# A ternary feed-forward as a pipeline over three groups of tiles, with normalisation and scaling on ScalarE

### What is the reference?

```python
def _layernorm(x, axis=-1, eps=1e-05):
    m = jnp.mean(x, axis=axis, keepdims=True)
    v = jnp.var(x, axis=axis, keepdims=True)
    return (x - m) / jnp.sqrt(v + eps)

def _L0_ffn_ref(x, packed_weight, weight_scale, bias):
    ...
    w = (enc.astype(jnp.float32) - 1.0).reshape(OUT_F, IN_F) * weight_scale
    act_scale = 127.0 / jnp.maximum(jnp.max(jnp.abs(x), axis=-1, keepdims=True), 1e-05)
    x_dq = jnp.clip(jnp.round(x * act_scale), -128.0, 127.0) / act_scale
    return jnp.einsum('bsi,oi->bso', x_dq, w) + bias

...
x = x + _L0_ffn_ref(_layernorm(x, axis=-1), L0_ffn_packed_weight, L0_ffn_weight_scale, L0_ffn_bias)
```

### Which lines change?

The loops of VectorE and ScalarE lead by two groups instead of one. A turn n now does the statistics, the offset (minus mean times reciprocal deviation) and the scales of group n + 2, the rounding of group n + 1, and the residual of group n. The normalisation (rstd times x plus offset) and the scaling become ScalarE activations with a scale and a bias for each row. The loops of TensorE and GpSimd stay as they are.

```diff
@@ -1703,7 +1703,7 @@
     X, ps = env["X"], env["ps"]
     stats = sb("stats", [P, 2, QUAD, 6])
     moments = sb("moments", [P, 2, QUAD, 2])
-    lnvar, rstd = sb("lnvar", [P, 2, QUAD]), sb("rstd", [P, 2, QUAD])
+    lnvar, rstd, offset = (sb(n, [P, 2, QUAD]) for n in ("lnvar", "rstd", "offset"))
     xn = [sb(f"xn{u}", [P, QUAD, P]) for u in range(2)]
     amax, inv, scale, back = (sb(n, [P, 2, QUAD]) for n in ("amax", "inv", "scale", "back"))
     xs = [sb(f"xs{u}", [P, QUAD, P]) for u in range(2)]
@@ -1713,7 +1713,9 @@
     bias, wscale, loaded = env["tern_bias"], env["tern_wscale"], env["tern_loaded"]
     stats_ready, moments_ready = sem("stats_ready"), sem("moments_ready")
     lnvar_ready, rstd_ready = sem("lnvar_ready"), sem("rstd_ready")
-    quant_step = sem("quant_step")
+    offset_ready, xn_ready = sem("offset_ready"), sem("xn_ready")
+    amax_step = sem("amax_step")
+    scale_ready, xs_ready = sem("scale_ready"), sem("xs_ready")
     xq_ready = sem("xq_ready")
     back_ready = sem("back_ready")
     xb_ready = sem("xb_ready")
@@ -1743,75 +1745,110 @@
         def _(act):
             act.preload_act_table_set(ACT_SET_EXP)
 
+            def evacuate(b, w, live):
+                if live(b):
+                    act.wait_ge(turned, b + 1)
+                    nc.scalar.activation(xqT[w][:, :, :], ps[:, w, 0:2 * P].bitcast(BF16)
+                                         .rearrange("p (t d) -> p t d", t=QUAD), ACT.Copy).then_inc(xqT_ready, 1)
+
+            def deviation(b, w, live):
+                if live(b):
+                    act.wait_ge(moments_ready, b + 1)
+                    nc.scalar.activation(lnvar[:, w, :], moments[:, w, :, 1], ACT.Ln,
+                                         bias=env["eps"][:, :]).then_inc(lnvar_ready, 1)
+                    act.wait_ge(lnvar_ready, b + 1)
+                    nc.scalar.activation(rstd[:, w, :], lnvar[:, w, :], ACT.Exp, scale=-0.5).then_inc(rstd_ready, 1)
+
+            def norm(b, w, live):
+                if live(b):
+                    act.wait_ge(offset_ready, b + 1)
+                    q = quad_of(X, b)
+                    for t in range(QUAD):
+                        last = nc.scalar.activation(xn[w][:, t, :], q[:, t, :], ACT.Identity,
+                                                    bias=offset[:, w, t:t + 1], scale=rstd[:, w, t:t + 1])
+                    last.then_inc(xn_ready, 1)
+
+            def scaled(b, w, live):
+                if live(b):
+                    act.wait_ge(scale_ready, b + 1)
+                    wait(act, xq_ready, b - 1)
+                    for t in range(QUAD):
+                        last = nc.scalar.activation(xs[w][:, t, :], xn[w][:, t, :], ACT.Identity,
+                                                    bias=env["magic"][:, :], scale=scale[:, w, t:t + 1])
+                    last.then_inc(xs_ready, 1)
+
             def step(n, u, live):
                 v = 1 - u
-                if live(n):
-                    act.wait_ge(turned, n + 1)
-                    nc.scalar.activation(xqT[u][:, :, :], ps[:, u, 0:2 * P].bitcast(BF16)
-                                         .rearrange("p (t d) -> p t d", t=QUAD), ACT.Copy).then_inc(xqT_ready, 1)
-                b = n + 1
-                if live(b):
-                    act.wait_ge(moments_ready, b + 1)
-                    nc.scalar.activation(lnvar[:, v, :], moments[:, v, :, 1], ACT.Ln,
-                                         bias=env["eps"][:, :]).then_inc(lnvar_ready, 1)
-                    act.wait_ge(lnvar_ready, b + 1)
-                    nc.scalar.activation(rstd[:, v, :], lnvar[:, v, :], ACT.Exp, scale=-0.5).then_inc(rstd_ready, 1)
-            sequence_loop(act, NQ, 1, 0, step)
+                deviation(n + 2, u, live)
+                norm(n + 2, u, live)
+                evacuate(n + 1, v, live)
+                scaled(n + 2, u, live)
+            sequence_loop(act, NQ, 2, 0, step)
 
         @block.vector
         def _(dve):
             dve.wait_ge(loaded, 32)
 
+            def statistics(b, w, live):
+                if live(b):
+                    q = quad_of(X, b)
+                    for t in range(QUAD):
+                        last = nc.vector.bn_stats(stats[:, w, t, :], q[:, t, :])
+                    last.then_inc(stats_ready, 1)
+
+            def aggregate(b, w, live):
+                if live(b):
+                    wait_alone(dve, env, stats_ready, b + 1)
+                    for t in range(QUAD):
+                        last = nc.vector.bn_aggr(moments[:, w, t, :], stats[:, w, t, :])
+                    last.then_inc(moments_ready, 1)
+
+            def quantised(b, w, live):
+                if live(b):
+                    dve.wait_ge(xs_ready, b + 1)
+                    wait(dve, turned, b - 1)
+                    nc.vector.tensor_scalar(xq[w][:, :, :], xs[w][:, :, :], MAGIC, 127.0, ALU.subtract,
+                                            ALU.min).then_inc(xq_ready, 1)
+
+            def offsets(b, w, live):
+                if live(b):
+                    dve.wait_ge(rstd_ready, b + 1)
+                    nc.vector.scalar_tensor_tensor(offset[:, w, :], moments[:, w, :, 0], -1.0, rstd[:, w, :],
+                                                   ALU.mult, ALU.mult).then_inc(offset_ready, 1)
+
+            def residual(b, w, live):
+                if live(b):
+                    dve.wait_ge(out_ready, b + 1)
+                    dve.wait_ge(back_ready, b + 1)
+                    dve.wait_ge(xb_ready, b + 1)
+                    q = quad_of(X, b)
+                    for t in range(QUAD):
+                        last = nc.vector.scalar_tensor_tensor(q[:, t, :], ps[:, 2 + w, t * P:(t + 1) * P],
+                                                              back[:, w, t:t + 1], xb[w][:, t, :], ALU.mult, ALU.add)
+                    last.then_inc(x_ready, 1)
+
+            def scales(b, w, live):
+                if live(b):
+                    dve.wait_ge(xn_ready, b + 1)
+                    nc.vector.tensor_reduce(amax[:, w, :], xn[w][:, :, :], AX, ALU.max,
+                                            apply_absolute_value=True).then_inc(amax_step, 1)
+                    dve.wait_ge(amax_step, 2 * b + 1)
+                    nc.vector.tensor_scalar(amax[:, w, :], amax[:, w, :], 1e-5, 1.0 / 127.0, ALU.max,
+                                            ALU.mult).then_inc(amax_step, 1)
+                    dve.wait_ge(amax_step, 2 * b + 2)
+                    nc.vector.reciprocal(scale[:, w, :], amax[:, w, :]).then_inc(scale_ready, 1)
+                    wait(dve, x_ready, b - 1)
+                    nc.vector.tensor_scalar(back[:, w, :], amax[:, w, :], wscale[:, :], None, ALU.mult).then_inc(back_ready, 1)
+
             def step(n, u, live):
                 v = 1 - u
-                b = n + 1
-                if live(b):
-                    q = quad_of(X, b)
-                    for t in range(QUAD):
-                        last = nc.vector.bn_stats(stats[:, v, t, :], q[:, t, :])
-                    last.then_inc(stats_ready, 1)
-                    wait_alone(dve, env, stats_ready, b + 1)
-                    for t in range(QUAD):
-                        last = nc.vector.bn_aggr(moments[:, v, t, :], stats[:, v, t, :])
-                    last.then_inc(moments_ready, 1)
-                if live(n):
-                    dve.wait_ge(out_ready, n + 1)
-                    dve.wait_ge(xb_ready, n + 1)
-                    dve.wait_ge(back_ready, n + 1)
-                    q = quad_of(X, n)
-                    for t in range(QUAD):
-                        last = nc.vector.scalar_tensor_tensor(q[:, t, :], ps[:, 2 + u, t * P:(t + 1) * P],
-                                                              back[:, u, t:t + 1], xb[u][:, t, :], ALU.mult, ALU.add)
-                    last.then_inc(x_ready, 1)
-                if live(b):
-                    q = quad_of(X, b)
-                    s = 5 * b
-                    dve.wait_ge(rstd_ready, b + 1)
-                    for t in range(QUAD):
-                        last = nc.vector.tensor_scalar(xn[v][:, t, :], q[:, t, :], moments[:, v, t, 0:1],
-                                                       rstd[:, v, t:t + 1], ALU.subtract, ALU.mult)
-                    last.then_inc(quant_step, 1)
-                    dve.wait_ge(quant_step, s + 1)
-                    nc.vector.tensor_reduce(amax[:, v, :], xn[v][:, :, :], AX, ALU.max,
-                                            apply_absolute_value=True).then_inc(quant_step, 1)
-                    dve.wait_ge(quant_step, s + 2)
-
-                    nc.vector.tensor_scalar(amax[:, v, :], amax[:, v, :], 1e-5, 1.0 / 127.0, ALU.max,
-                                            ALU.mult).then_inc(quant_step, 1)
-                    dve.wait_ge(quant_step, s + 3)
-                    nc.vector.reciprocal(scale[:, v, :], amax[:, v, :]).then_inc(quant_step, 1)
```

(27 more changed lines are left out.)

### What does the profiler show before the change?

The page is one execution under the profiler, slowest core; times in us unless marked ns, Lnnn a source line. Parts: engine busy times, 40 slices in busy tenths (PEclk is TensorE's granted clock), DMA queues, the critical chain, the costliest instruction groups (busy, mean ns, idle before and its releaser), DMA issues. The chain is left out here.

```text
span 4461.9 us, 151456 instructions
## 1 busy us (share of the span) xinstructions
PE 4151.8 (93%) x51003; PEld 2730.7 (61%) x51005; DVE 3759.0 (84%) x9029; ACT 3596.7 (81%) x12939; POOL 3144.2 (70%) x4201
## 2 busy tenths in 40 slices
PE   6949999999999999999999999999999999777885
PEld 3426656666666666666666666666666666445543
DVE  4779989888889889889889888889889886788497
ACT  6938868888888888888888888888888887688435
POOL 2522278888888888888788888888889886444262
PEclk8969999999999999999999999999999999899986
DMA  2000000000000000000000000000000000000000
GB/s 64 0 21 1 0 8 2 2 3 17 13 2 2 2 21 9 2 3 2 21 8 2 2 12 12 8 2 3 17 12 2 2 2 2 1 0 0 29 1 20
DMA packets 38631, 37.27 MB, mean 8 GB/s; under 512 B 11382, under 2 KB 30068, under 8 KB 37748
## 3 DMA queue, kind: packets, MB, share of 16 engines
q1 hardware_dynamic: 38004, 28.97, 2.3%
HBM read 26.86 MB, written 2.10 MB: 6 GB/s over the span
## 5 line engine op out<-in xcount | busy, mean ns | idle before, releaser
L2326 ACT ACTIVATE stack_prob<-ps,stack_shift_by 128x128 f32<-128x128 f32 x3072 | 1078.8, 377 | 2.3 <-DVE stack_shift_by L2448 1.7
L2254 POOL TENSOR_TENSOR stack_qk<-stack_qk,stack_rsin 128x512 f32<-128x512 f32 x768 | 968.8, 1272 | 42.5 <-DVE stack_rsin L2473 42.5
L2261 POOL TENSOR_TENSOR stack_qk<-stack_qk,stack_inv 128x512 f32<-128x512 f32 x768 | 793.3, 1044 | 221.8 <-ACT stack_inv L2345 221.8
L2646 PE MATMUL ps<-local_wqkv,stack_xsT 128*128 128x512 f32 x1536 | 799.9, 603 | 3.8 <-DVE stack_rsin L2473 2.0
L2268 POOL TENSOR_TENSOR stack_prob<-stack_prob,stack_rs 128x512 f32<-128x512 f32 x768 | 791.0, 1041 | 1.7 <-DVE stack_rs L2455 1.7
L2326 ACT ACTIVATION_READ_ACCUMULATOR stack_prob<-ps,stack_shift_by 128x1 f32 x3072 | 669.6, 218 | 1.4 <-issue 1.4
L2448 DVE TENSOR_REDUCE stack_shift_by<-ps 128x4 f32<-128x512 f32 x768 | 524.1, 682 | 77.4 <-PE ps L2725 72.5
L2473 DVE TENSOR_TENSOR stack_rsin<-ps,stack_sin_t 128x256 f32<-128x256 f32 x1536 | 572.0, 413 | 4.7 <-issue 4.7
L2462 DVE TENSOR_TENSOR stack_qk<-ps,stack_cos_t 128x512 f32<-128x512 f32 x768 | 525.3, 684 | 38.9 <-ACT stack_sq L2334 37.8
L2480 DVE TENSOR_REDUCE stack_ss<-stack_sq 128x8 f32<-128x512 f32 x768 | 513.5, 669 | 0.7 <-ACT stack_sq L2334 0.7
L2334 ACT ACTIVATE stack_sq<-ps 128x512 f32<-128x512 f32 x768 | 467.9, 609 | 57.0 <-PE ps L2646 49.9
(11 more groups left out here) (342 smaller groups left out, 8555.1 us busy)
## 6 DMA issues: line engine op xcount, KB each, us to landing
local_wqkv<-L_ffn_Wqkv SPq DMA_DIRECT2D x30, 256.0 KB, 2.7
local_wo<-L_ffn_Wo SPq DMA_DIRECT2D x6, 512.0 KB, 4.6
out<-quantised_res SPq DMA_DIRECT2D x8, 256.0 KB, 2.3
local_w<-L_ffn_W SPq DMA_DIRECT2D x6, 341.0 KB
local_wqkv<-L_ffn_Wqkv SPq DMA_DIRECT2D x1, 1536.0 KB, 6.2
early_L_decay<-c_decay SPq DMA_DIRECT2D x1, 1024.0 KB, 10.9
local_w<-L_ffn_W SPq DMA_DIRECT2D x12, 64.0 KB
load_raw<-L_ffn_w SPq DMA_DIRECT2D x8, 64.0 KB, 1.9
```

Source lines behind the costliest of these rows:

```text
L2254: nc.gpsimd.tensor_tensor(qk[w][:, j, :, :], qk[w][:, j, :, :], rsin[j % 2][:, :, :], ALU.add).then_inc(rot_ready, 1)
L2261: nc.gpsimd.tensor_tensor(qk[w][:, j, :, :], qk[w][:, j, :, :], bcast(inv[:, w, 8 * j:8 * j + 8].unsqueeze(2), [P, 8, LH]), ALU.mult).then ...
L2326: last = nc.scalar.activation(prob[w][:, g, j, :], ps[:, 4 + g % 2, j * P:(j + 1) * P], ACT.Exp, bias=shift_by[:, w, h:h + 1], accum_out=s ...
L2646: nc.tensor.matmul(proj_bank(j), xsT[w][:, :], wqkv[:, 512 * j:512 * j + 512], start=True, stop=True).then_inc(proj_ready, 1)
```

### How long did it take before?

| | |
|---|---|
| median of 3 runs | 4461.92 us (4461.86 to 4462.62) |
| the profiled execution's own time | 4463.79 us |
| span of the profiled execution | 4461.9 us |
| busy over the span: PE, DVE, ACT, POOL | 4151.8, 3759.0, 3596.7, 3144.2 us |
| the ternary stage's normalisation on DVE, 32 times 128x128 | 15.2 us |
| its scaling on DVE, 32 times 128x128 | 7.0 us |
| its largest magnitude on DVE, 8 times 128x512 | 5.5 us |
| its residual on DVE, 32 times 128x128 | 9.0 us |
| its evacuation on ACT, 8 times 128x512 | 4.8 us |
| its addition of the bias on POOL, 8 times 128x512 | 10.1 us |

### Faster or slower?

Run time stayed within half a per cent, down by 0.27%.

The changed kernel takes 4449.34 us (median of 8 runs, 4441.28 to 4455.09) against 4461.89 us for the kernel before (8 runs beside it, 4458.58 to 4463.51): 12.55 us less. The ratio is 0.9973 with a 95% interval of 0.9962 to 0.9983, which is a gain of 7.6 to 17 us. The profiled execution of the changed kernel is its slowest one, 4455.09 us with a span of 4453.3 us.

The account below looks back on a forecast made before the run. VectorE was taken to bound the ternary stage; turns of about 5.3 us would end it near 294 to 295 instead of 310.9 us, and 17 us carried to the end gave 4445 us, range 4440 to 4451 us.

Parts of the forecast that it names:

- VectorE as the limit before: Ternary feed-forward before the change: VectorE bounds the time, busy 49.94 of 60 us, at 7.7 us per group of four tiles.
- a ring: Ternary stage after the change: each turn is a chain from statistics through ScalarE's normalisation to reduction and 128x4 operations, 4.75 us.
- 4.75 us for the ring: Turn in the ternary stage, summed from statistics 0.87 to hand-overs 0.2 us, with scaling, quantisation, residual and evacuation beside it.
- 5.3 us if GpSimd's addition held the 128x4 operations up: Ternary turn if GpSimd's addition, starting after the residual, holds up the reduction and 128x4 operations until it ends: about 5.3 us.
- a ScalarE pass: New 128x128 passes on ScalarE in the ternary stage: 0.33 us for one, 1.35 us for four.
- the 0.2 us of hand-overs: Term of the ternary turn for hand-overs in the ring through both engines, 0.2 us of its 4.75 us.
- 16 to 19 us out of the stage: Ternary stage: ends near 294 to 295 instead of 310.9 us, saving 16 us, or 19 if GpSimd holds nothing up.
- the first scale: Ternary stage: the starting point at 253.3 us from which the turns were counted.
- The 35.7 us: Ternary stage: predicted span from the first scale at 253.3 us to the eighth at about 289 us.
- the 0.8 us in which VectorE waited for the product: Ternary turn before the change: VectorE waits 0.8 us for the product; the change puts other work into it.
- the stage's gain to the end unchanged: Behind the ternary stage: nothing depends on when it begins, so 17 us is carried to the kernel's end.
- The strongest way to a slower end: Ternary stage: hand-overs and small ScalarE passes cost so much that a turn exceeds 8 us; kernel ends at 4474 us.

### Why was the prediction right, and where it was off?

**The main cause.** The kernel is 12.55 us faster (4461.89 to 4449.34 us, ratio 0.9973, 0.9962 to 0.9983) because the ternary stage takes 47.41 instead of 62.46 us. In that stage, which starts each group's work on VectorE and ScalarE two groups ahead of its residual instead of one, the longer lead is worth 8.0 us: with the lead of two groups alone, both operations still on VectorE, the stage took 54.46 us. Moving the normalisation and the scaling to ScalarE on top of it is worth the other 7.05 us. With the longer lead and the normalisation alone put back on VectorE it took 52.78 us, with the scaling alone put back 50.60 us.

**What bounds the stage.** The prediction took VectorE as the limit before, and after the change a ring, a closed chain of waits through VectorE and ScalarE. The second holds as it stands, the first in part: before, VectorE was busy 52.03 of 62.46 us, and once a turn it waited 0.8 us for the product, a chain through ScalarE and TensorE, so its work alone did not make up the turn. After the change VectorE is busy 32.58 and ScalarE 34.95 of 47.41 us, neither full, and each waits for the other once or twice a turn.

**The size of a turn.** The prediction gave 4.75 us for the ring, or 5.3 us if GpSimd's addition held the 128x4 operations up. Measured were 5.12 us and, in the loop, 5.2 to 5.3 us. The 5.3 was near by luck, not by that step. The 128x4 operation took 0.17 us beside the addition's end (the addition from 264.78 to 266.05 us, the operation from 265.94 us), and 0.20 us at most in the stage. Only at the stage's start, where GpSimd makes two additions in a row until 248.13 us, was a small operation held: the first offset took 0.60 instead of 0.16 us and ended at 248.15 us. With the addition of the kernel before started later, on the reduction, the 128x4 tensor_scalar was held too: it took 0.73 us and ended with the addition. In the changed kernel the normalisation ends so late that the addition is nearly done.

**The step that was mis-sized: a ScalarE pass.** The prediction estimated 0.33 us for a 128x128 pass and 1.35 us for four, from a 128x1024 and a 128x4 row. Four take 1.65 us, and one alone 0.48 us. That is 0.3 us a turn in the normalisation. It also puts the scaling into the ring, which the prediction had left beside it: the logarithm could start at 262.51 us, when the moments were ready, but started at 262.80, behind the scaling; that is another 0.3 us. Less the 0.2 us of hand-overs, which the prediction added though the spans between starts hold them already, this turns its 4.75 into 5.12 us. The estimate drew a line between two rows of unlike form: the 128x1024 row (1.24 us) has scale and bias from a column, as the new passes do, but the 128x4 row of 0.2 us, the exponential, has a constant as its scale. The logarithm, 128x4 with its bias from a column, takes 0.30 us in the kernel before. "ScalarE: Activation LUTs" in the Trainium skill, section "What ACT_TABLE_LOAD costs", gives 186 ns plus 0.833 ns an element, about 93 ns for each such operand, and 93 ns of overlap between neighbours. An estimate from that page is 479 ns for one and 1.64 us for four; the trace agrees, with 478 ns (median) and 1.65 us.

**The stage's gain.** The prediction took 16 to 19 us out of the stage and measured were 15.05 us. It put the first scale 4.65 us into the stage (253.3 us), the eighth 35.7 us later and the end 5.1 us after that. Measured were 5.4, 36.5 and 5.3 us. The first is late because its time was taken over from the kernel before, in which no offset stands ahead of the normalisation (the first took 0.60 us here) and the first normalisation took 1.43 instead of 1.65 us. The 35.7 us belong to neither of the prediction's two turns: seven turns of 4.75 us are 33.3 us, seven of 5.3 are 37.1 us.

**The lead.** The prediction named the 0.8 us in which VectorE waited for the product but gave the lead, the second group by which VectorE and ScalarE now run ahead, no size of its own, and laid its weight on the two operations taken off VectorE. The larger half came from the lead, with the order of work that goes with it (the rounding now stands ahead of the residual): VectorE's idle time in the stage went from 10.4 to 3.6 us with the lead alone, at almost the same work (52.03 and 50.88 us busy). The 10.4 us of idle time before, and the wait for the product in each turn, could have given the lead a size. The two moves without the lead were not tested, so the split holds in this order only.

**The rest of the kernel.** The prediction carried the stage's gain to the end unchanged, since nothing behind depends on when the stage begins. For the instructions that is so: the cross-attention behind had the same busy VectorE (227.19 and 227.33 us) and ScalarE. But its length depends on when TensorE's granted clock rises from 0.50. Six kernels, one profile each, all with the clock at 0.50 through the ternary stage, gave two groups of times: 252.5 to 252.7 us (clock 0.97 over it) for the kernel before, for both operations put back and for the normalisation put back; 256.5 to 257.0 us (clock 0.95) for the changed kernel, for the scaling put back, and for the kernel before with nothing but GpSimd's addition delayed. The last has none of the change, so the change is not needed for the 4.45 us that the changed kernel's profile loses there. Nor are such differences bound to what lies behind the stage: ahead of it, with the same instructions, the changed kernel's profile was 3.04 us shorter, at a clock of 0.95 instead of 0.93. The stack of layers further on was 4.09 us longer, at 0.99 in both; the cause was not found, and in those six kernels it took 3589 to 3597 us. With 15.05 us gained in the stage, 3.04 ahead of it and 9.6 lost behind, the profiled pair differs by about 8.6 us. In the medians 2.5 us of the 15.05 are missing, less than the interval (7.6 to 17.0 us) can tell from none. With idle matmuls in TensorE's waits of both kernels, the changed one was 13.9 us faster (4451.4 and 4437.54 us).

**The strongest way to a slower end**, hand-overs and small passes that make a turn longer than 8 us, did not come: between an engine's end and the other's start there are about 0.03 to 0.13 us in the timeline, and a turn takes 5.3 us at most. The prediction's 4474 us do not follow from turns of 8 us either: seven of them from 253.3 us and a tail of 5.1 end the stage at 314.4 us, 3.6 us later than before, which gives about 4465 us.

**What stays open.** What decides whether the clock rises 16 or 25 us into the next stage was not found. Nor was it tested whether the changed kernel meets the later moment more often than the kernel before: only one execution of each was profiled, and the changed kernel's was its slowest. Its runs spread over 14 us, against 5 us for those of before beside it, but 13 later runs of the kernel before spread over 14 us too, and the mean granted clock went from 0.964 in the changed kernel's slowest run to 0.967 in its fastest.

### What carries over to other kernels?

When an engine sits idle once a turn for a chain through others, first try one more group of lead: here that alone took 8.0 of 62.46 us away, with the same instructions on the same engines. Moving operations to an idle engine then helps by what it takes out of the ring, not by what it takes off the busy engine: here VectorE's busy time fell by 18.3 us (50.88 to 32.58) and the stage by 7.05. Price the pass in the exact form it will have (both scale and bias from a column: 0.48 us for one 128x128, 1.65 us for four). For a gain of a few tenths of a per cent, compare the changed stage's own time between profiles, and don't read single total times: a low clock behind the stage moved them by 4 us without any edit there.

### What did the runs show of the hardware?

- TensorE was busy for 12 us nearly without a break and stayed at 1.2 GHz: in the changed kernel it was busy 5.77 of 6.00 and 6.00 of 6.00 us from 305 to 317 us, with the granted clock at 0.50, before the level rose. In the kernel before, the same stage met the higher level 9 us earlier.
- The raised clock was lost again in a thin stretch: in both kernels with idle matmuls it was 1.00 for the first 6 us of the cross-attention, with 4.1 us of TensorE's work in them, and at 0.50 from about 7 and 8 us after its start.
- A tensor_scalar of VectorE on four elements a row was held by a GpSimd addition as a long one was: 0.73 instead of 0.17 us, ending with the addition.
- Idle matmuls brought 10.9 us in the kernel before (4462.31 to 4451.4 us) and 11.8 us in the changed one (4449.34 to 4437.54 us), of which the ternary stage and the one behind show only 5.2 and 3.0 us in the profiles. Most of the rest lies in the stack of layers with the cross-attention after it (3585.3 against 3592.2 us, and 3585.9 against 3596.3 us), where nothing was added. Without idle matmuls this stretch took 3589 to 3597 us in six kernels with the same instructions there, so part of it can be scatter; the cause was not tested.
